# A two-layer block on one core: attention scores over 64 rows with keys masked for four heads, four gate banks, and later zero fills

## The chip, the cores and the metric

The kernel runs on one core of one Trainium2 chip. The time is the device time of one execution in microseconds (us); lower is better. "Before" is the median of 3 runs.

## What is computed

The input x has 32 sequences of 32 tokens, each of 256 features (1024 tokens in all). Two layers are added onto it:

```python
# layer 0: per-sequence matrices, causal attention only inside a modulation, gated FFN
h0   = einsum('bct,bcd->bdt', x, weights[cond])            # 32 x 32 matrix per sequence
attn = attention(rmsnorm(h0, ln1_w), Wq, Wk, Wv, Wo)       # 16 heads of 16, causal over 32 tokens
mod  = 0.1 * tanh(attn @ A)                                # rank 16
h    = rmsnorm(h0, ln2_w)
gate = silu(h @ W_in.T + mod * (h @ A) @ B)
x    = x + h0 + (gate * (h @ W_up.T)) @ W_down.T
# layer 1: adapter per sequence, then a mixture of 16 experts (top 4) and a shared FFN
h1   = x @ W.T + adapter_delta(x, idx)
x    = x + sum_of_top4_experts(h1) + sigmoid(h1 @ sg) * shared_ffn(h1)
```

## The kernel before, in words

The program is written out by hand: each engine has its own list of instructions, and semaphores join them. Nothing is scheduled by a planner; the order in the text is the order on the engine.

Tokens lie in 8 tiles of 128 (4 sequences each); most products run over halves of 512 tokens. Weights and activations of the large products are split into a high and a low part, and `product` (L1344) makes three matmuls of each pair.

**Attention.** For each half the products for k, q and v are made (`qk`, `values`). ScalarE and VectorE copy k out of PSUM (`keep_k`, L667 and L1015) into `kx`, in 2 copies, each with the rows of every second head set to zero. The attention runs in 8 steps, one per tile u (`attention`, L1430). A step is the product of probabilities and values of tile u-2 (`pv`, L1414, 32 small matmuls), then the scores of tile u (`scores`, L1394): 16 small matmuls of 32 x 32 put the causal mask into four PSUM banks (L1404), and 32 matmuls of 32 rows and 32 columns with 64 moving columns add the scores (L1410). VectorE takes the maximum and subtracts it (`shift`), sums (`sums`), transposes (`turn`) and joins the two heads of a pair (`odd_heads`), ScalarE makes the exponentials and copies the even heads, GpSimd normalizes (L550) and makes low parts of weights. In every step VectorE's order is shift(u), turn(u-1), odd_heads(u-2), sums(u); TensorE waits ahead of step u for shift(u-1) and odd_heads(u-3), and in `pv` for turn(u-2). Between steps TensorE has other products: qk(1,1), qk(1,0), values(1), the product of Wo and A (L1483), and from step 4 on two units of h @ W_up.T (`up_unit`) per step, copied out by ScalarE (`keep_up`, L682).

**Modulation and gate.** After the last step come attn @ A' (L1495), h @ A, the last two up units, and the gate: 16 units, each a base product into one PSUM bank (`gate_base`) and one correction matmul (L1538) that uses `m_stack`. `m_stack` is written by VectorE (L1086, L1087) and ScalarE (L759). ScalarE applies silu (L787) and rounds the product with up (L781), VectorE multiplies (L1103) and makes the low part (L1097), and `down(f)` (L1540) uses two units. Units 0 to 3 have the banks 7, 4, 2, 3 and later ones 6 and 7 in turn; as down writes banks 0 to 3, down(0) waits for four silus (L1545).

**Transfers.** SyncE issues nearly all loads in one list: inputs and layer-0 weights, then zeros into slots_d (the expert slots, 47 tiles of 128 rows of 265 numbers) and sum_d (three sums of 1152 x 256) from the tile `fill` (L441, L445), then the shared-FFN weights after the last up unit, layer 1's weights and the expert weights e_gu (L476) after `mod_mm`, and dnB, dnB_raw and ramp after the last gate unit. GpSimd scatters into slots_d (L606) from 180 us on and adds into sum_d (L622) from 236 us on.

## Time and profile before

| | us |
|---|---|
| median of 3 runs | 353.87 (352.08 to 355.49) |
| the profiled execution | 348.27 |
| its span, first to last instruction | 346.5 |
| TensorE busy (matmuls; weight loads) | 303.1; 263.3 |
| VectorE, ScalarE, GpSimd busy | 221.4, 180.7, 154.6 |
| mean granted TensorE clock | 0.964 |

The profile is one execution. Its matmul times are pipelined (a matmul's own duration is longer than the distance to the next), so distances between starts are what counts. "issue" marks time in which an engine waited for nothing that the profile shows. Part 3 of the page counts the packets of each transfer queue: q8 instruction has 25 packets and 0.41 MB, q14 instruction 13 packets and 0.11 MB.

### The profile page before, as it was taken

The page shows a single profiled execution, that of the slowest core. Times are in us where ns is not written, and L with a number is a line of the kernel's source. Part 1 is how long each engine was busy: PE and PEld are TensorE (multiplying, and loading weights), DVE is VectorE, ACT ScalarE, POOL GpSimd, SP SyncE. Part 2 cuts the span into 40 slices and gives each one's busy share as a digit, 9 for nine tenths or more (in the row PEclk, how much of TensorE's full clock was granted, in tenths as well). Part 3 has the DMA queues.
Part 4 walks back from the last instruction along what each step waited for, and adds up shares of the span by engine and source line. Part 5 has one row for each costly group of instructions (what it writes and reads, how often), then busy time and mean ns, then how long its engine had stood idle before and what let it go on. Part 6 is the DMA issues. An engine that isn't in the chain of part 4 may idle for free.

```text
span 346.5 us, 8149 instructions
## 1 busy us (share of the span) xinstructions
PE 303.1 (87%) x2905; PEld 263.3 (76%) x2905; DVE 221.4 (64%) x611; ACT 180.7 (52%) x396; POOL 154.6 (45%) x124
## 2 busy tenths in 40 slices
PE   0899777799996999989879999789999999999970
PEld 0468565577685989879658889759999999999860
DVE  3585667375226347669495588857676677666956
ACT  1354551565355354566645556546666666666600
POOL 3600133265100025270027777565677777777700
PEclk9999698999998999999999999989999999999995
DMA  4388999000059900470005432925787888788793
GB/s 146 104 309 265 317 318 347 9 4 4 2 156 315 373 6 2 93 152 0 1 10 163 149 125 99 330 67 105 109 144 128 125 133 133 127 137 128 108 344 123
DMA packets 46754, 49.47 MB, mean 143 GB/s; under 512 B 4908, under 2 KB 45036, under 8 KB 46716
## 3 DMA queue, kind: packets, MB, share of 16 engines
q1 hardware_dynamic: 38588, 38.71, 37.0%
q0 software_dynamic: 8128, 10.25, 18.6%
q8 instruction: 25, 0.41, 0.5%
q14 instruction: 13, 0.11, 0.1%
HBM read 27.86 MB, written 21.07 MB: 141 GB/s over the span
## 4 chain that ended last, share of the span: by engine, by line
PE 56%; issue 13%; DMA 12%; POOL 8%; DVE 8%; ACT 2%; POOLq 0%; SPq 0%; DVEq 0%; ACTq 0%
PE bank L1348 21%; PE quad L1348 19%; POOL slots_d L606 7%; DMA sum_d<-y,dest 3%; DMA slot_rows<-slots_d 3%; PE quad L1670 3%; DMA sums_in<-sum_d 2%; DMA slots_d<-rows,slot 2%; PE quad L1410 2%; PE quad L1424 2%; DVE g_sb L1103 2%; PE bank L1706 1%; PE bank L1707 1%; PE quad L1715 1%; DMA wgath<-in_cond_w,cond_rows 1%
## 5 line engine op out<-in xcount | busy, mean ns | idle before, releaser
L622 POOL DMA_INDIRECT sum_d<-y,dest x44 | 68.7, 1561 | 26.5 <-issue 10.9
L606 POOL DMA_INDIRECT slots_d<-rows,slot x32 | 33.2, 1038 | 12.8 <-issue 9.5
L1348 PE MATMUL quad<-e_gu_h,e_in_h 128*128 x94 | 34.5, 367 | 0.9 <-DVE e_in_l L1269 0.9
L1348 PE MATMUL quad<-e_gu_h,e_in_l 128*128 x94 | 30.3, 322 | 0.0
L1348 PE MATMUL quad<-e_gu_l,e_in_h 128*128 x94 | 30.3, 322 | 0.0
L550 POOL TENSOR_TENSOR ex<-ex,rtotal 128x512 f32<-128x512 f32 x8 | 10.2, 1270 | 43.9 <-DVE rtotal L1044 43.9
L892 ACT ACTIVATE sil<-quad 128x176 f32<-128x176 f32 x47 | 14.9, 318 | 26.1 <-PE quad L1348 26.1
L1269 DVE TENSOR_TENSOR e_in_l<-quad,e_in_h 128x256 fp32r<-128x256 f32 x47 | 19.8, 424 | 11.9 <-ACT e_in_h L888 11.5
L1275 DVE TENSOR_TENSOR act<-sil,quad 128x128 f32<-128x128 f32 x47 | 13.5, 288 | 19.7 <-ACT sil L892 18.8
L900 ACT ACTIVATE y<-bank,wd 128x256 f32<-128x256 f32 x44 | 20.9, 474 | 6.9 <-PE bank L1707 6.9
L1097 DVE TENSOR_TENSOR act_l<-g_sb,act_h 128x512 fp32r<-128x512 f32 x16 | 11.1, 694 | 17.8 <-PE quad L1348 10.2
L781 ACT ACTIVATE act_h<-g_sb 128x512 fp32r<-128x512 f32 x16 | 10.1, 631 | 22.9 <-DVE g_sb L1103 22.9
L1348 PE MATMUL quad<-wd_h,act_h 128*128 128x256 f32 x64 | 19.0, 297 | 2.8 <-ACT g_sb L787 2.8
L1103 DVE TENSOR_TENSOR g_sb<-g_sb,up 128x512 f32<-128x512 f32 x16 | 15.3, 956 | 7.1 <-issue 6.3
L1282 DVE TENSOR_TENSOR actT_l<-bank,actT_h 128x256 fp32r<-128x256 f32 x47 | 19.6, 418 | 0.0
L1670 PE MATMUL quad<-consts,slot_rows 128*128 128x128 f32 x94 | 18.4, 279 | 1.0 <-DMA slot_rows<-slots_d 0.8
L888 ACT ACTIVATE e_in_h<-quad 128x256 fp32r<-128x256 f32 x47 | 17.7, 378 | 2.7 <-PE quad L1670 2.6
L1348 PE MATMUL quad<-wd_l,act_h 128*128 128x256 f32 x64 | 18.8, 293 | 0.0
L1348 PE MATMUL quad<-wd_h,act_l 128*128 128x256 f32 x64 | 18.7, 292 | 0.0
L1348 PEld LDWEIGHTS quad<-e_gu_h,e_in_h 128*128 128x128 f32 x94 | 17.6, 188 | 1.4 <-issue 1.1
L574 POOL TENSOR_TENSOR sgu_l<-sgu,sgu_h 128x512 fp32r<-128x512 f32 x2 | 2.6, 1292 | 35.5 <-ACT sgu_h L765 35.5
L911 ACT ACTIVATE actT_h<-bank 128x256 fp32r<-128x256 f32 x47 | 17.8, 379 | 0.3
(339 smaller groups left out, 1035.5 us busy)
## 6 DMA issues: line engine op xcount, KB each, us to landing
slot_rows<-slots_d SPq DMA_DIRECT2D x47, 132.5 KB
e_gu<-in_e_gu SPq DMA_DIRECT2D x8, 704.0 KB, 9.4
slots_d<-fill SPq DMA_DIRECT2D x5, 1060.0 KB, 12.4
sum_d<-fill SPq DMA_DIRECT2D x3, 1152.0 KB, 13.0
dnA<-in_e_dn SPq DMA_DIRECT2D x2, 1024.0 KB, 8.6
sums_in<-sum_d SPq DMA_DIRECT2D x2, 1024.0 KB, 7.1
sgu<-in_s_gu SPq DMA_DIRECT2D x10, 128.0 KB, 2.3
res<-in_x SPq DMA_DIRECT2D x2, 512.0 KB, 4.2
```

Source lines behind the costliest of these rows:

```text
L606: pool.indirect_dma_start(slots_d, bass.IndirectOffsetOnAxis(slot[:, i * TOPK + k:i * TOPK + k + 1], 0), rows[:, i, :], None, bounds_check ...
L622: pool.indirect_dma_start(sum_d[s % SUMS], bass.IndirectOffsetOnAxis(dest[:, s:s + 1], 0), y[:, s % RING, :], None, bounds_check=TOK + P - ...
L888: A(e_in_h[:, s % 2], bank[2 + s % 2][:, 0:D].rearrange("p (k n) -> p k n", k=KC), ACT.Copy).then_inc(r_hi, 1)
L892: A(sil[:, s % 2], bank[s % 2][:, 0:IM], ACT.Silu).then_inc(r_sil, 1)
L900: A(y[:, r, :], bank[6 + s % 2][:, 0:D], ACT.Copy, scale=wd[:, s:s + 1]).then_inc(r_y, 1)
L911: A(actT_h[:, s % 2], bank[4 + s % 2][:, 0:2 * P], ACT.Copy).then_inc(r_act_hi, 1)
L1103: V.tensor_tensor(g_sb[:, i % 3, :], g_sb[:, i % 3, :], up[:, i // 2, half(i % 2)], ALU.mult).then_inc(act_ready, 1)
L1269: V.tensor_tensor(e_in_l[:, q], bank[2 + q][:, 0:D].rearrange("p (k n) -> p k n", k=KC), e_in_h[:, q].bitcast(F32), ALU.subtract).then_inc ...
L1275: V.tensor_tensor(act[:, q, 0:P], sil[:, q, 0:P], bank[q][:, IM:IM + P], ALU.mult)
L1282: V.tensor_tensor(actT_l[:, q], bank[4 + q][:, 0:2 * P], actT_h[:, q].bitcast(F32), ALU.subtract).then_inc(r_actT, 1)
L1348: ins = MM(out, a_, b_, start=start and j == 0, stop=stop and j == len(parts) - 1, **kw)
L1670: ins = TR(bank[2 + s % 2][:, P * k:P * k + P], slot_rows[:, s % RING, P * k:P * k + P], I)
```

## The change

- Keys are masked for four heads: `kx` holds four copies instead of two, each with every fourth head's rows kept (`four_of`). ScalarE and VectorE each write 4 x 512 columns per half instead of 2 x 512. The tile moves behind `attnT`.
- The causal mask goes in with one matmul of the whole array per bank (4 instead of 16), and the scores are 16 matmuls of 64 rows and 32 columns with 128 moving columns (instead of 32 of 32 rows with 64). `pv` reads the transposed probabilities at other columns; its number of matmuls stays.
- The gate uses four banks in turn (7, 4, 5, 6). Two bases are issued ahead of their corrections instead of four; unit i waits for the silu of unit i-4; down(0) has no wait for silu any more.
- ScalarE copies m_stack before the last two `keep_up` and before it loads the table for silu.
- The fill of slots_d waits for the last `pv` instead of the hidden state and the load of W_down; the fill of sum_d moves behind the loads of dnB, dnB_raw and ramp.

```diff
--- before.py
+++ after.py
@@ -54,7 +54,7 @@
 
 def const_columns():
     at = 0
-    for name, n in (("ident", P), ("batch_of", 4), ("head_of", 8), ("pair_of", 2), ("causal", 32), ("adapter_of", 1),
+    for name, n in (("ident", P), ("batch_of", 4), ("four_of", 4), ("pair_of", 2), ("causal", 32), ("adapter_of", 1),
                     ("before", P), ("iota_e", EXP), ("tile_edge", TILES),
                     ("iota_s", SLOT_TILES), ("token", TILES), ("spare", 1), ("low_row", 1)):
         CONSTS[name] = (at, n)
@@ -76,7 +76,7 @@
 
     put("ident", np.eye(P))
     put("batch_of", p[:, None] // SEQ == np.arange(4)[None])
-    put("head_of", p[:, None] // HD == np.arange(8)[None])
+    put("four_of", p[:, None] // HD % 4 == np.arange(4)[None])
     put("pair_of", p[:, None] // HD % 2 == np.arange(2)[None])
     put("causal", np.where(np.arange(SEQ)[None] <= p[:, None] % SEQ, 0.0, NEG))
     put("adapter_of", p[:, None] // RANK)
@@ -178,8 +178,8 @@
         zone_a = top[0]
         qT = sb("qT", [P, KC, TOK])
         v_sb = sb("v_sb", [P, TILES, D])
-        kx = sb("kx", [P, KC, 2, TOK])
         attnT = sb("attnT", [P, BATCH, KC, SEQ])
+        kx = sb("kx", [P, KC, 4, TOK])
         zone_b = top[0] = zone_a + 6 * 8 * TOK
         top[0] += 2 * HEADS * P * 4
         ex = sb("ex", [P, 3, 512])
@@ -380,7 +380,7 @@
 
         def gate_bank(i):
 
-            return (7, 4, 2, 3)[i] if i < 4 else 6 + i % 2
+            return (7, 4, 5, 6)[i % 4]
 
         def up_bank(i):
             return 4 + (i + 1) % 4
@@ -434,16 +434,11 @@
 
 
             sp.wait_ge(zero_set, 2)
-            sp.wait_ge(hid_ready, TILES)
-            sp.wait_ge(ld_down, 16)
+            sp.wait_ge(pv_ready, TILES)
             for s in range(0, SLOT_TILES, 8):
                 n = min(8, SLOT_TILES - s)
                 sp.dma_start(slots_d[s * P:(s + n) * P, :].rearrange("(s p) c -> p s c", p=P),
                              spread(fill[:], 1, n)).then_inc(filled, 16)
-
-            for a in range(SUMS):
-                sp.dma_start(sum_d[a].rearrange("(s p) d -> p s d", p=P),
-                             spread(fill[:, 0:D], 1, TILES + 1)).then_inc(sum_zeroed, 16)
 
             def load_sgu(f):
 
@@ -492,6 +487,9 @@
             load_dnB(dnB[:, EXP // 2:], EXP // 2)
             load_dnB(dnB_raw[:], 0)
             sp.dma_start(ramp[:], t["ramp_b"]).then_inc(ld_cond, 16)
+            for a in range(SUMS):
+                sp.dma_start(sum_d[a].rearrange("(s p) d -> p s d", p=P),
+                             spread(fill[:, 0:D], 1, TILES + 1)).then_inc(sum_zeroed, 16)
             for f in range(2, len(SHC)):
                 sp.wait_ge(sgu_mm, 2 * f - 2)
                 load_sgu(f)
@@ -666,8 +664,8 @@
 
             def keep_k(h):
                 act_e.wait_ge(k_mm, 2 * h + 2)
-                for e in range(2):
-                    ins = A(kx[:, 1, e, half(h)], bank[qk_bank(h, 1) + 1][:, :], ACT.Copy, scale=K["pair_of"][:, e:e + 1])
+                for e in range(4):
+                    ins = A(kx[:, 1, e, half(h)], bank[qk_bank(h, 1) + 1][:, :], ACT.Copy, scale=K["four_of"][:, e:e + 1])
                 ins.then_inc(kx_act, 1)
 
             def keep_q(h):
@@ -750,13 +748,12 @@
             for h in range(2):
                 act_e.wait_ge(mod_mm, h + 1)
                 A(thm[:, half(h)], bank[h][SEQ * h:SEQ * h + RANK, :], ACT.Tanh).then_inc(mod_act, 1)
-            for i in range(2 * TILES - 2, 2 * FC):
-                keep_up(i)
-            A(warm[:, 2:3], K["ident"][:, 0:1], ACT.Silu)
             act_e.wait_ge(m_zero, 1)
             for h in range(2):
                 act_e.wait_ge(m_ready, h + 1)
                 A(m_stack[64:64 + RANK, half(h)], m_sb[:, half(h)], ACT.Copy).then_inc(mod_act, 1)
+                keep_up(2 * FC - 2 + h)
+            A(warm[:, 2:3], K["ident"][:, 0:1], ACT.Silu)
 
             def high_parts(i):
 
@@ -1014,8 +1011,8 @@
             qkv_low(2)
             def keep_k(h):
                 dve.wait_ge(k_mm, 2 * h + 1)
-                for e in range(2):
-                    ins = V.tensor_scalar(kx[:, 0, e, half(h)], bank[qk_bank(h, 1)][:, :], K["pair_of"][:, e:e + 1], None, ALU.mult)
+                for e in range(4):
+                    ins = V.tensor_scalar(kx[:, 0, e, half(h)], bank[qk_bank(h, 1)][:, :], K["four_of"][:, e:e + 1], None, ALU.mult)
                 ins.then_inc(kx_dve, 1)
 
             def keep_v(g):
@@ -1400,15 +1397,15 @@
                     pe.wait_ge(kx_dve, u // 4 + 1)
                 group = [slice(SEQ * j, SEQ * j + SEQ) for j in range(4)]
                 for j in range(4):
+                    MM(quad[:, j, 0:P], ident_b[:], spread(causal_b[:], 1, 4), start=True, stop=False,
+                       skip_group_check=True)
+                for c in range(KC):
                     for b4 in range(4):
-                        MM(quad[group[b4], j, 0:P], ident_b[group[j], group[j]], spread(causal_b[group[j], :], 1, 4),
-                           start=True, stop=False, skip_group_check=True)
-                for c in range(KC):
-                    for j in range(4):
-                        for b4 in range(4):
+                        for r in range(2):
+                            heads = slice(P // 2 * r, P // 2 * r + P // 2)
                             at = slice(P * u + SEQ * b4, P * u + SEQ * b4 + SEQ)
-                            ins = MM(quad[group[b4], j, 2 * SEQ * c:2 * SEQ * c + 2 * SEQ], qT[group[j], c, at],
-                                     kx[group[j], c, :, at], start=False, stop=True, skip_group_check=True)
+                            ins = MM(quad[group[b4], 2 * c + r, 0:P], qT[heads, c, at], kx[heads, c, :, at],
+                                     start=False, stop=True, skip_group_check=True)
                 ins.then_inc(scored, 1)
 
             def pv(u):
@@ -1423,7 +1420,7 @@
                         for b4 in range(4):
                             ins = MM(quad[group[j], b4, P:2 * P].rearrange("p (e c q) -> p e c q", e=2, c=KC)[:, :, c, :],
                                      v_sb[group[b4], u, P * c + SEQ * j:P * c + SEQ * j + SEQ],
-                                     exT[group[b4], u % 2, P * j + 2 * SEQ * c:P * j + 2 * SEQ * c + 2 * SEQ],
+                                     exT[group[b4], u % 2, 2 * P * c + 2 * SEQ * j:2 * P * c + 2 * SEQ * j + 2 * SEQ],
                                      start=True, stop=True)
                 ins.then_inc(pv_ready, 1)
 
@@ -1511,16 +1508,16 @@
 
                 if i < 2:
                     pe.wait_ge(up_ready, 2 * FC - 1 + i)
-                elif i == 4:
+                elif i < 4:
                     pe.wait_ge(m_ready, 2)
-                elif i > 4:
-                    pe.wait_ge(silu_ready, 1 if i == 5 else i - 1)
+                else:
+                    pe.wait_ge(silu_ready, i - 3)
                 f, h = i // 2, i % 2
                 at = slice(P * f, P * f + P)
                 product(bank[gate_bank(i)][:, :], [(wg_h[:, k, at], wg_l[:, k, at]) + hT_half(h)[k] for k in range(KC)],
                         stop=False)
 
-            for i in range(4):
+            for i in range(2):
                 gate_base(i)
 
             def gate_unit(i):
@@ -1541,8 +1538,6 @@
                 if f % 2 == 0:
                     pe.wait_ge(wgd_lo, 4 if f < 4 else f // 2 + 3)
                 pe.wait_ge(act_lo, 2 * f + 2)
-                if f == 0:
-                    pe.wait_ge(silu_ready, 4)
                 for i in range(TILES):
                     at = slice(P * i, P * i + P)
                     ins = product(bank[i // 2][:, D * (i % 2):D * (i % 2) + D],
@@ -1553,8 +1548,8 @@
                 if f < FC - 1:
                     ins.then_inc(down_f, 1)
 
-            for i in range(4):
-                gate_mod(i)
+            gate_mod(0), gate_mod(1)
+            gate_unit(2), gate_unit(3)
             for f in range(FC):
                 if f + 2 < FC:
                     gate_unit(2 * f + 4), gate_unit(2 * f + 5)
```

## Rows read from the trace of the kernel before

**Rows 1.** Chain of waits, 30 to 75 us: start us, us, what.
```profile
32.76 2.95 PE bank L1348 x12
...
36.20 2.34 issue
...
39.48 5.42 PE bank L1348 x12
...
50.20 2.87 issue
...
55.64 2.75 PE bank L1348 x6
...
67.40 2.18 issue
```

**Rows 2.** Timeline of TensorE: start us, us, engine, line, operation, tiles, count.
```profile
53.07 0.48 PE L1424 MATMUL quad<-exT,v_sb 32*32 32x64 f32 x33 [2.87 <-issue]
53.35 0.39 PE L1404 MATMUL quad<-causal_b,ident_b 32*32 32x128 bf16 x16
53.52 0.88 PE L1410 MATMUL quad<-kx,qT 32*32 32x64 f32 x64
54.33 1.31 PE L1483 MATMUL bank<-a_raw,wo 128*128 128x16 f32 x8
...
59.48 0.50 PE L1348 MATMUL bank<-hT_h,wu_h 128*128 128x512 f32 x1 [1.10 <-issue]
```

**Rows 3.** Stages: window, us; busy PE, PEld, DVE, ACT, POOL; clock, DMA share, GB/s.
```profile
29.50:60.50 31.00, 24.52 (x534) 19.54 (x533) 21.48 (x34) 14.24 (x24) 7.18 (x5) 0.83 1.04 320
...
39.00:45.00 6.00, 6.00 (x65) 4.22 (x56) 4.05 (x6) 1.38 (x4) 1.93 (x1) 0.52 1.11 317
...
70.30:74.85 4.55, 4.55 (x159) 3.61 (x157) 3.42 (x6) 2.98 (x5) 2.31 (x2) 1.00 0.03 7
...
109.77:114.32 4.55, 4.55 (x25) 4.55 (x26) 1.99 (x4) 2.23 (x4) 0.00 (x0) 0.64 1.04 382
```

**Rows 4.** DMA queues, all packets of 38.55 to 43.2 us: packets, MB, share.
```profile
q1 hardware_dynamic: 1414, 1.48, 110.9%
```

**Rows 5.** DMA queues, 43.2 to 43.4 us.
```profile
q8 instruction: 1, 0.02, 35.6%
```

**Rows 6.** DMA queues, all packets of 69.58 to 70.8 us.
```profile
q8 instruction: 1, 0.02, 6.8%
```

**Rows 7.** Timeline of TensorE, mask and scores of step 6 and the next product.
```profile
73.89 0.32 PE L1404 MATMUL quad<-causal_b,ident_b 32*32 32x128 bf16 x13
74.00 0.88 PE L1410 MATMUL quad<-kx,qT 32*32 32x64 f32 x64
74.81 0.50 PE L1348 MATMUL bank<-hT_h,wu_h 128*128 128x512 f32 x1
```

**Rows 8.** Groups by form, 30 to 125 us: count, busy us, mean ns, idle before.
```profile
L1036 DVE TENSOR_REDUCE peak<-quad 128x16 f32<-128x512 f32 x8 | 5.5, 692 | 16.0 <-PE quad L1410 16.0
...
L1032 DVE TENSOR_TENSOR b_stack<-b_raw,b_stack 16x1024 fp32r<-16x1024 f32 x1 | 2.0, 1967 | 0.0
```

**Rows 9.** Timeline of ScalarE ahead of the gate.
```profile
99.57 1.15 ACT L759 ACTIVATE m_stack<-m_sb 16x512 fp32r<-16x512 f32 x2
103.11 0.60 ACT L787 ACTIVATE g_sb<-bank 128x512 f32<-128x512 f32 x1 [2.39 <-PE bank L1538]
```

**Rows 10.** Timeline of TensorE: first corrections of the gate, start of down(0).
```profile
102.69 0.62 PE L1538 MATMUL bank<-m_stack,b_stack 128*128 128x512 f32 x2
...
109.77 0.55 PE L1348 MATMUL quad<-wd_h,act_h 128*128 128x256 f32 x1 [2.84 <-ACT g_sb L787]
```

**Rows 11.** Timeline of VectorE: masked keys of the first half, and its next work.
```profile
25.74 1.40 DVE L1018 TENSOR_SCALAR kx<-bank,consts 128x512 f32<-128x512 f32 x2
29.66 1.29 DVE L986 TENSOR_TENSOR hT_l<-quad,hT_h 128x512 fp32r<-128x512 f32 x2 [2.51 <-ACT hT_h L650]
```

**Rows 12.** Timeline of ScalarE: first reads of e_gu.
```profile
147.14 3.50 ACT L794 ACTIVATE e_gu_h<-e_gu 128x704 fp32r<-128x704 f32 x5
```

## The prediction, made before the change was run

> **What bounds the kernel now.** I read the chain of waits first, limited to the attention stretch, then TensorE's timeline inside it, then the table by stage, the DMA queues of short windows, and last the timelines of ScalarE and VectorE ahead of the gate products.
>
> The chain of 30 to 75 us lies wholly on TensorE, and a fifth of it is "issue": long pieces of 2.34, 2.87 and 2.18 us [rows 1] and one of 1.10 [rows 2], 8.5 us together, beside two short ones (0.5 us). Nothing the program waits for ends them. They come at equal distances in the program. From the resumption at 53.07 to the one at 59.48 TensorE ran 33 + 16 + 64 + 8 matmul records and the 6 of one up unit [rows 2]; each record has its own weight load, so 254 instructions. The page's part 3 has 25 instruction packets of 0.41 MB, 16 KB each, which is 256 instructions of 64 bytes. So TensorE runs out of its page of program and waits for the next.
>
> Two things make that happen. First density: one attention step issues 32 small products of 128 records in about 1.5 us, with weight loads 288 instructions, more than a page. Second the transfer queues: from 29.5 to 60.5 us they are full (share 1.04, 320 GB/s) [rows 3], after that nearly empty [rows 6]. That traffic is the zero fill of slots_d and sum_d. After the resumption at 38.55 no instruction packet appears for 4.65 us among the fills [rows 4]; it comes at 43.2 [rows 5]. After the resumption at 69.58, queues empty, the packet is there by 70.8 [rows 6]. With full queues a page comes some 3 us later. The idle time also costs clock: from 39 to 45 us the granted clock is 0.52, the 1.2 GHz level instead of 2.4 [rows 3], and twelve 512-column products take 5.42 us instead of 2.95; the six after the second stall take 2.75 [rows 1], about 1.4 too many. So the low clock costs 3.9 us on top of 9.0 us idle. Without idle time a later step takes 4.55 us, all of it TensorE, with VectorE busy for 3.42 [rows 3].
>
> The second place is ahead of the first down product. ScalarE finishes its table load, the two m_stack copies and then waits for the gate's first product until 103.11 [rows 9]; VectorE stands the same way. Four gate bases are issued before any correction product, so the first finished gate comes late, and down(0) starts at 109.77 after 2.84 us of idle TensorE [rows 10], then runs at a mean clock of 0.64 for 4.55 us [rows 3].
>
> **The change part by part.**
> *Scores.* In records: causal 16 becomes 4 (full height), scores 64 become 32. With loads that is 88 instructions less in each of 8 steps, 704 in all, nearly three pages. A step drops from 288 + 24 instructions to 200 + 24.
> Time of the matmuls themselves: now 16 mask records start within 0.18 us and 64 score records take 0.81 us to the next product's start at 74.81 [rows 7]. The mask becomes 4 records of 128 columns. A full-height record of 512 columns takes some 0.25 us (2.95 us for 12) [rows 1], so 128 columns take 0.06 and the mask 0.23. The 32 score records of 128 columns would take 32 x 0.06 = 1.8 us one after another, 0.9 with the two row halves side by side, and 0.3 if they only start as close as now (8 to 13 ns). The mask row shows starts 11 ns apart for 128 columns each [rows 7], so tiles that share a row group do overlap; I take 0.45. Two more changes of array form come in (32 rows to full, full to 64): the present change at 74.81 comes 0.14 us after the last score started, so I take 0.12 each. Per step: 0.23 + 0.45 + 0.24 = 0.92 against 0.99. I count zero; the ends are -0.2 and +1.4 us per step.
> The Trainium skill (TensorEngine Tiling, Key Properties) says changing the tiling mode drains TensorE, and its speedup table gives 2x for 64 rows against 4x for 32. By that rule the scores would take the 0.9 us of two halves side by side. This is the second rival below.
> *Keys.* Each half writes four masked copies instead of two, on ScalarE and VectorE alike. VectorE does two in 1.40 us at 25.74 and is then idle for 2.51 us before 29.66 [rows 11]; the added 1.4 us lies in that gap (ScalarE has the same gap). If it did not, values(0) would wait at most 1.4 us. The second half is not covered; it is in the walk below.
> *Fills moved.* The slots fill (6.4 MB) waits for the last attention product, the sums fill (3.7 MB) goes behind the dnB and ramp loads. So pages arrive fast in the attention stretch. Queued behind the slots fill on SP are sgu, sdn, the layer-1 weights and e_gu, 7.3 MB. Together 13.7 MB at 320 GB/s [rows 3] is 43 us: from about 78 to 121. ScalarE first reads e_gu at 147.14 [rows 12], 133 after the gains below, so the cover is 12 us; if it were gone, each us late would cost one. Sums are first needed by the first send, 80 us later. Zero.
> *Walk of the attention stretch* from 32.8 (first product after scores(0)) to the step that starts at 73.24. Step by step: scores(1) end at 36.6 and qk(1,0) at 39.5; VectorE copies keys (four passes now) until 38.5, shifts scores(1) (two) until 39.95 and turns step 0 until 40.65, so TensorE waits 1.1. Values(1) end at 45.4; VectorE has had half of wu_l and step 2, and odd heads of 0 come at 46.2: 0.8. The first two up units end at 52.0, odd heads of 1 at 52.4, after v and wu_l: 0.4. The next pair ends at 57.1; VectorE has had the 1.97 us split of b_stack [rows 8], and odd heads of 2 come at 58.3: 1.2. Step 6 then starts at 63.1, with TensorE as the bound again, against 73.24: -10.1 us. So of the 12.9 us of idle time and low clock some 3.5 come back as waits for VectorE (the sum by parts, -9.4, and the walk differ by 0.7, its rounding). At one position (the page that ends in step 7) the request comes late again, a stall of 1.9 us, which I count by half: -9.2.
> *Gate.* Two bases, then their corrections: the correction comes at 102.69 now [rows 10], after four bases of 1.36 us (six products of 0.227), so the bases begin at 97.25; after two of them it comes at 99.97, 2.7 us earlier. For this the m_stack copies must not stand behind the table load; they are moved ahead of it, and end by 97.3. Silu(0) starts 2.7 us earlier, at 100.4. TensorE does the same six gate units until 106.8, by when act_low(1), 4.8 us behind silu(0), is done: down(0) starts 3.0 us earlier, without idle time, so at 2.4 GHz in 4.55 x 0.64 = 2.9 us. -4.6 us. Later rounds are TensorE's own work and don't change; four banks instead of two loosen their wait on ScalarE. If the clock gain doesn't come: -3.0.
> Sum: -9.2 - 4.6 = -13.8 us. The profiled execution has 348.27 us (span 346.5), so 334.5. The median of the runs shown is 353.87, 1.6% above it; taking the same difference off it gives **340.1 us**. Everything from x1 on is shifted, not changed.
>
> **The rivals.**
> 1. Stalls stay: page waits are not caused by density and queues, or new ones arise at other positions. For it: one 2.18 us stall came with empty queues [rows 1]. Against: it came in a step of 288 instructions. Only the gate gain is left: 353.87 - 4.6 = 349.3. The Trainium skill (Runtime: NRT & Kernel Launch, Instruction fetch mechanics) says a page crossing is "mostly hidden"; by that rule the idle time has another cause and would stay. The trace disagrees so far: the stalls lie 254 instructions apart.
> 2. Scores of 64 rows run at half the overlap: 0.9 instead of 0.45, and each added change of form waits for the last record to end (0.23 us, an estimate from the 0.88 us that 64 records last when their starts span 0.67): 1.6 us against 0.99, some +5 us over eight steps: 345. Against: the mask records [rows 7] overlap within a row group.
> 3. Slower: fewer, lighter matmuls and the waits of 1.0 to 1.7 us for VectorE keep the clock at the low level in the whole stretch. Seen once: 39 to 45 us. Place: the eight product groups from qk(1,0) to the pair ahead of step 8, each +2.5 us (5.42 against 2.95) [rows 1]: +20, less 13.8: 360. It decides from idle pieces as long as those of 2.3 us; my walk has none, and a gap of 2.18 us left the clock up.
> 4. More than forecast: the runs without profile, 1.6% slower, have longer stalls, which go too: 336.
>
> **How the numbers follow.** Forecast (336 to 344) 0.62; rival 1 0.10; rival 2 0.12; rival 3 0.04; rival 4 0.12. 1% of the time (3.5 us) is about what can be told from no change. Forecast, 2 and 4 are all faster by more; of rival 1 half. So faster 0.90, same 0.06, slower 0.04. Range: down to 334 for rival 4 and the lower score bound, up to 347 for rival 2 with one stall left.
>
> **What would show it.** Right: in the chain of 30 to 65 us no "issue" piece over 1 us save one; VectorE-ended waits in their place; clock 1.0; down(0) within 1 us of the sixth gate unit and about 2.9 us long; the mask and scores of a step in under 1.1 us; slots_d fills from about 78 us and e_gu landed by 121. Wrong: stalls every 256 instructions as before, product groups of 5.4 us in attention, or e_gu read late by ScalarE.

## The result, and the profile after

The kernel after takes 334.00 us in the median of 10 runs (331.28 to 335.69), the kernel before 352.27 us in 10 runs beside them (346.29 to 355.49; the 353.87 above were three of these). The ratio is 0.9608, 95% interval 0.9543 to 0.9673: 18.3 us less by the medians. The ratios here and below leave out every run over 1.5% longer than the fastest of its kernel beside it (seven of these ten of before, and the profiled run of d3 below), so that 0.9608 stands for 13.6 us only, from 347.3 to 333.7 by the means. The profiled execution of after has 333.96 us, span 332.2, against 348.27 and 346.5: 14.3 us less.

The page of the kernel after, its parts 1 to 4 (slices of part 2 are 8.3 us):

```profile
PE 297.8 (90%) x2553; PEld 259.2 (78%) x2553; DVE 225.7 (68%) x615; ACT 182.0 (55%) x400; POOL 157.9 (48%) x124
...
PEclk9999999999999999999999999699999999999996
DMA  4374000009999908950144329328878887788793
...
q8 instruction: 22, 0.36, 0.5%
...
PE 48%; DVE 15%; DMA 12%; POOL 9%; issue 9%; ACT 5%; POOLq 0%; SPq 0%; ACTq 0%; DVEq 0%
```

352 matmul records less and three instruction packets less (25 before), as counted in the prediction. (Each small f32 matmul of the program stands in the traces as two records, so the 16 score matmuls of a step are 32 records, and the 32 of before were 64.) The transfer queues are nearly empty in slices 5 to 9 (33 to 75 us) and full in 10 to 14 (75 to 116); the granted clock is up from 19 to 210 us, to the end of the scatter.

The chain of waits of the kernel after, 32 to 71 us (start us, us, what):

```profile
32.24 3.00 PE bank L1345 x12
35.27 2.42 ACT kx L668 x4
37.69 1.68 ACT wu_h L697 x2
...
51.78 1.97 DVE b_stack L1029
...
54.55 0.57 issue
...
56.39 0.84 PE quad L1421 x43
...
58.16 2.94 PE bank L1345 x12
61.10 0.79 PE quad L1421 x46
61.89 0.33 PE quad L1400 x4
62.22 0.60 PE quad L1407 x32
62.81 2.95 PE bank L1345 x12
65.76 0.79 PE quad L1421 x46
```

Beside [rows 1]: none of the "issue" pieces of 2.34, 2.87 and 2.18 us is left (the longest is 0.57 and is VectorE's), and twelve 512-column products take 2.94 to 3.00 us, not 5.42. From 35.3 to 56.4 us the chain runs over ScalarE and VectorE, from there on over TensorE alone, in steps of 4.66 us (61.10 to 65.76). What TensorE waited for from 29.5 to 80 us, by the view of waits (total, times, longest):

```profile
PE quad L1421 <- DVE attnT L1051: 1.0, 1, 1.0
PE quad L1421 <- DVE ex L1034: 1.0, 1, 1.0
```

And the same windows as in [rows 3]: a stretch, one step, and down(0):

```profile
39.00:45.00 6.00, 4.94 (x139) 4.39 (x146) 5.51 (x10) 5.80 (x11) 1.94 (x1) 1.00 0.01 3
60.95:65.65 4.70, 4.70 (x113) 3.45 (x112) 3.45 (x7) 4.11 (x7) 3.66 (x3) 1.00 0.01 3
...
94.77:97.64 2.87, 2.87 (x25) 2.86 (x24) 2.17 (x4) 1.27 (x3) 0.00 (x0) 1.00 1.12 215
```

From 39 to 45 us the granted clock is 1.00 (2.4 GHz) where it was 0.52, and the DMA share 0.01 where it was 1.11; down(0) takes 2.87 us at 1.00 instead of 4.55 at 0.64.

The gate, first ScalarE's timeline:

```profile
84.72 0.63 ACT L754 ACTIVATE m_stack<-m_sb 16x512 fp32r<-16x512 f32 x1
...
86.07 1.28 ACT L756 ACT_TABLE_LOAD   x1
...
88.40 0.60 ACT L784 ACTIVATE g_sb<-bank 128x512 f32<-128x512 f32 x1 [0.83 <-PE bank L1535]
```

and TensorE's:

```profile
87.97 0.62 PE L1535 MATMUL bank<-m_stack,b_stack 128*128 128x512 f32 x2
...
94.77 0.28 PE L1345 MATMUL quad<-wd_h,act_h 128*128 128x256 f32 x1
```

These answer to [rows 9] and [rows 10]: copies before the table load, the correction after two bases, and down(0) straight behind the last correction, without the 2.84 us wait.

Where the time went, by three markers of the timelines: the first product with A' (the end of attention), the last part of x1 (the end of layer 0's gated FFN), and the end of the span.

| us | attention until | then until x1 | rest | span |
|---|---|---|---|---|
| before | 89.8 | 62.1 | 194.6 | 346.5 |
| after | 77.8 | 57.4 | 197.1 | 332.2 |
| difference | -12.0 | -4.7 | +2.5 | -14.3 |

The start of attention moves a little from execution to execution: the first score matmul of the 14 profiled kernels comes between 31.6 and 32.2 us. From it to the end of attention before took 58.0 us and after 46.2.

### The profile page after: what moved, and what is told of

Its sections match the earlier page's. It is cut to its first block, busy times and chain, and to the rows that moved or that the text cites. A ratio compares the mean times of both kernels' runs of the same rounds, so it can differ in the third digit from the quotient of the medians.

```text
span 332.2 us, 7453 instructions
## 1 busy us (share of the span) xinstructions
PE 297.8 (90%) x2553; PEld 259.2 (78%) x2553; DVE 225.7 (68%) x615; ACT 182.0 (55%) x400; POOL 157.9 (48%) x124
## 4 chain that ended last, share of the span: by engine, by line
PE 48%; DVE 15%; DMA 12%; POOL 9%; issue 9%; ACT 5%; POOLq 0%; SPq 0%; ACTq 0%; DVEq 0%
PE bank L1345 18%; PE quad L1345 18%; POOL slots_d L604 8%; DMA slot_rows<-slots_d 4%; PE quad L1665 3%; DMA sum_d<-y,dest 3%; DVE g_sb L1100 2%; DMA sums_in<-sum_d 2%; DMA slots_d<-rows,slot 2%; DVE dnA_l L1301 1%; PE quad L1421 1%; PE bank L1701 1%; PE bank L1702 1%; PE bank L1689 1%; PE bank L1690 1%
## 5 line engine op out<-in xcount | busy, mean ns | idle before, releaser
L604 POOL DMA_INDIRECT slots_d<-rows,slot x32 | 34.5, 1079 | 12.8 <-issue 9.5
L1665 PE MATMUL quad<-consts,slot_rows 128*128 128x128 f32 x94 | 19.5, 291 | 2.1 <-DMA slot_rows<-slots_d 2.0
L1345 PE MATMUL quad<-wd_h,act_h 128*128 128x256 f32 x64 | 18.2, 284 | 0.3 <-DVE act_l L1094 0.3
L1345 PEld LDWEIGHTS quad<-e_gu_l,e_in_h 128*128 128x128 f32 x94 | 18.2, 194 | 0.0
L1345 PE MATMUL quad<-wd_l,act_h 128*128 128x256 f32 x64 | 18.1, 283 | 0.0
L1345 PEld LDWEIGHTS quad<-e_gu_h,e_in_l 128*128 128x128 f32 x94 | 18.0, 192 | 0.0
```

The costliest lines, as they stand in the source:

```text
L604: pool.indirect_dma_start(slots_d, bass.IndirectOffsetOnAxis(slot[:, i * TOPK + k:i * TOPK + k + 1], 0), rows[:, i, :], None, bounds_check ...
L1345: ins = MM(out, a_, b_, start=start and j == 0, stop=stop and j == len(parts) - 1, **kw)
L1665: ins = TR(bank[2 + s % 2][:, P * k:P * k + P], slot_rows[:, s % RING, P * k:P * k + P], I)
```

## The experiments

The change has three parts that can be made alone: the fills (F), the scores with the keys (S), the gate with the m_stack copies (G). Each was undone in the kernel after and made alone in the kernel before. The diffs below show the main lines of each edit and leave out the rest of the same part. The medians are of 4 runs each, and the ratios are to the runs of before beside them, so they compare only within one of these groups; the kernel before had 352.66 us (7 runs) beside a1 to a3 and b1, 351.99 (7) beside b2, b3, c1 and d1, 354.42 (7) beside a4, c2, d2 and d3.

### Undoing one part

Fills early again (a1_early_fills: slots and sums filled where they were), scores and keys of before (a2_old_scores: 16 mask matmuls of 32 x 32, 32 score matmuls, two key copies), gate, waits and m_stack order of before (a3_old_gate):

```diff
-            sp.wait_ge(pv_ready, TILES)
+            sp.wait_ge(hid_ready, TILES)
+            sp.wait_ge(ld_down, 16)
...
+            for a in range(SUMS): ...
```

> The changed kernel with both zero fills back at their early place. My theory (a page of program comes some 3 us later among the fills): a page then needs about 6.5 us from request to resumption, the 180 instructions behind the request take 3 to 4.5 us, so the first three or four pages of the attention stretch stall TensorE by 1 to 3 us each, partly under waits for VectorE: 3 to 6 us slower than the changed kernel, ratio to before 0.970 to 0.978. Rival (only the number of small instructions matters): no change, 0.961.

```diff
-                    MM(quad[:, j, 0:P], ident_b[:], spread(causal_b[:], 1, 4), ...)
+                    for b4 in range(4):
+                        MM(quad[group[b4], j, 0:P], ident_b[group[j], group[j]], ...)
...
-                for e in range(4):
+                for e in range(2):
```

> The changed kernel with the 32-row scores, small masks and two key copies of before. My theory: a step has 288 small instructions again, a page needs 3.3 us even with empty queues, so about one page in three stalls by 2 us, three in the stretch, and some are hidden: 2 to 6 us slower than the changed kernel, ratio 0.967 to 0.978. Rival (the empty queues alone remove the stalls, and the added key copies and changes of form cost): faster than the changed kernel by 1 to 2 us, 0.957.

```diff
-            return (7, 4, 5, 6)[i % 4]
+            return (7, 4, 2, 3)[i] if i < 4 else 6 + i % 2
...
-            for i in range(2):
+            for i in range(4):
                 gate_base(i)
```

> The changed kernel with the gate's banks and order and the m_stack order of before. My theory: 4.6 us slower, ratio 0.974; down(0) again some 2.8 us after the last gate unit and partly at the low clock. Rival (it follows work that would wait for VectorE and ScalarE anyway): under 2 us slower, 0.966.

### One part alone

The same edits the other way round, made in the kernel before: b1_late_fills, b2_new_scores, b3_new_gate.

```diff
+            sp.wait_ge(pv_ready, TILES)
-            sp.wait_ge(hid_ready, TILES)
-            sp.wait_ge(ld_down, 16)
```

> The kernel before with the two zero fills at their new places, nothing else. My theory: the instruction packets come about 1 us after the resumption everywhere; stalls shrink but stay in dense steps: 3 to 7 us faster than before, ratio 0.980 to 0.991. Rival (fills are hidden): same, 1.0. Other rival (fills are all of it): 0.965 to 0.970.

```diff
+                    MM(quad[:, j, 0:P], ident_b[:], spread(causal_b[:], 1, 4), ...)
-                    for b4 in range(4):
...
+                for e in range(4):
-                for e in range(2):
```

> The kernel before with the 64-row scores, whole-array masks and four key copies, fills early, old gate. My theory: fewer pages and pages that span a product pair, but each still comes some 3 us late among the fills: 3 to 8 us faster than before, ratio 0.977 to 0.991. Rival (changes of form and key copies eat it): same or slower, 1.0.

```diff
+            return (7, 4, 5, 6)[i % 4]
-            return (7, 4, 2, 3)[i] if i < 4 else 6 + i % 2
...
+            for i in range(2):
-            for i in range(4):
```

> The kernel before with the new gate banks and order and the new m_stack order alone. My theory: 4.6 us faster, ratio 0.987; first correction product 2.7 us earlier, down(0) 3.0 us earlier and 2.9 instead of 4.5 us long. Rival (no clock gain): 3.0 us, 0.9915.

Measured, all six, with TensorE's idle time of the kind "issue" up to the end of attention (pieces over 0.3 us):

| run | parts | issue pieces | attention until | then until x1 | rest | median | ratio to before (interval) |
|---|---|---|---|---|---|---|---|
| before | none | 2.34, 2.87, 1.10, 0.39, 2.18 | 89.8 | 62.1 | 194.6 | | |
| b1 | F | 2.42, 0.78 | 80.9 | 63.3 | 196.3 | 340.96 | 0.9687 (0.9507 to 0.9867) |
| b2 | S | 2.73 | 83.0 | 62.2 | 198.5 | 342.86 | 0.9725 (0.9648 to 0.9801) |
| b3 | G | 2.12, 3.26, 0.76, 2.06, 1.76, 1.01 | 91.2 | 57.4 | 198.2 | 348.57 | 0.9896 (0.9818 to 0.9974) |
| a3 | F, S | none | 78.0 | 62.0 | 195.1 | 337.25 | 0.9646 (0.9522 to 0.9770) |
| a1 | S, G | 2.39 | 82.8 | 57.3 | 196.2 | 338.28 | 0.9670 (0.9546 to 0.9794) |
| a2 | F, G | 2.14 | 80.5 | 57.4 | 197.1 | 336.93 | 0.9630 (0.9497 to 0.9762) |
| after | F, S, G | none | 77.8 | 57.4 | 197.1 | 334.00 | 0.9608 (0.9543 to 0.9673) |

Three things follow. First, the gate is a term of its own: with G the middle stretch is 57.3 to 57.4 us, without it 62.0 to 62.2 (63.3 in b1, whose clock stayed low for longer there), whatever the attention before it does. Second, F and S are not additive. Alone they bring the end of attention 8.9 and 6.8 us earlier, together 11.8 to 12.0. Each alone leaves one long stall and its low clock; only both leave none. b1 was expected to gain 3 to 7 us and gained 11.7 by the medians; its ratio lies in the range of its rival that the fills are all of it (0.965 to 0.970), but its trace still has a stall of 2.42 us. b2 was expected to gain 3 to 8 us and gained 9.1. a1 and a2 fell into their ranges (4.3 and 2.9 us slower than after), but with one long stall each, not the three or four that were expected. Third, the rest of the program varies by 4 us from run to run without visible relation to the parts (194.6 to 198.5), and the one execution that was profiled of before lies at its short end. Each trace is one execution, so a difference of a few tenths of a us between two of them proves nothing.

What one stall costs is seen in the chain of waits of a2:

```profile
50.91 0.44 PE quad L1407 x26
51.35 2.14 issue
53.49 0.49 PE quad L1407 x23
53.98 5.42 PE bank L1345 x12
```

and by the window table of a1 (columns as in [rows 3]), for 6 us from its resumption at 47.82:

```profile
47.85:53.85 6.00, 6.00 (x80) 4.84 (x81) 4.55 (x10) 1.08 (x3) 2.04 (x2) 0.58 1.11 282
```

In a1 the granted clock is 0.58 there. In a2 2.14 us of idle time, and behind them twelve products that take 5.42 instead of 2.95 us, are 4.6 us. The stall covers waits for VectorE (a2 has 0.2 us of them, after 2.0), which leaves 2.8; a2's attention ends 2.7 us later than that of after. The wait of 1.0 us near 40 us that after has for VectorE is the price of the two added key copies: a2 and b1, with two copies, don't have it.

The wait itself: in a1, with the queues full of fills, no instruction packet appears from 35.8 to 45.2 us. The DMA queues of that stretch, all packets, have one line:

```profile
q1 hardware_dynamic: 2571, 2.68, 109.5%
```

The next instruction packet came at 45.3 us. In the kernel after, where TensorE stood at the same instruction (it starts its third step at 40.0 us in both), it came at 41.3. So full queues delayed it by 4.0 us, and TensorE ran dry at 45.4.

Empty queues are no promise, though. b1 has the fills out of the way, and for the 4.3 us behind its resumption at 54.13 its queues carry one packet, of another queue (54.1 to 58.4 us, all packets):

```profile
q14 instruction: 1, 0.01, 0.8%
```

The packet of q8 that TensorE needed came at 58.5, 4.4 us after the resumption, and the one that ended the stall of 2.42 us, at 51.3, was 2.8 us behind the point where the page before ended (48.5). In a2 they came 2.9 and 4.5 us behind (51.0 and 58.0), and in the kernel before the page behind the stall of 2.18 us came at 67.2, 4.3 us after the resumption at 62.87, with queues as empty. The other pages of a2 and b1 up to 80 us took 0.6 to 1.6 us. What delays a packet when the queues are empty is not shown.

What the traces do show is where the pieces lie. Counted in the records of TensorE (matmuls, weight loads and semaphore instructions), all 19 "issue" pieces from 0.17 us on that the timelines of the matmuls in before, b1, b2, b3, a1 and a2 have from 29 us to the end of attention end at instructions that are whole multiples of 256 apart. b3 has five such distances in a row; two of them by the table by stage (columns as in [rows 3]; the missing one or two are semaphore instructions, which it doesn't count):

```profile
46.28:53.47 7.19, 6.43 (x128) 5.96 (x127) 5.71 (x9) 1.51 (x3) 2.35 (x2) 0.63 1.11 280
64.09:71.08 6.99, 5.97 (x127) 4.38 (x128) 3.42 (x6) 3.48 (x6) 1.05 (x1) 0.76 0.02 6
```

And each of them ends 2.2 to 2.8 us after a packet of q8. So a stall is the time from one page's end to the packet, plus about 2.5 us, less the time that the 256 instructions between take. Late packets raise the first term; a denser program lowers the last: up to the end of attention TensorE takes 3.0 to 4.5 us for 256 instructions in before (at 2.4 GHz), and in after 4.8 to 9.0, waits for VectorE included.

In b3, whose attention stretch is that of before, the stalls came at other instants and in other sizes (10.97 us of them against 8.88), and attention ended 1.4 us later. The sum of the stalls is a number of the execution, not of the program alone. By the medians b3 gained 3.4 us where 4.6 were expected.

### Is a late page enough?

a4_sums_early: only the sums fill (3.7 MB) at its old place, the slots fill late.

```diff
+            sp.wait_ge(hid_ready, TILES)
+            sp.wait_ge(ld_down, 16)
+            for a in range(SUMS): ...
             sp.wait_ge(pv_ready, TILES)
```

> The kernel after, with only the sums fill (3.7 MB) put back to its old place ahead of the attention products, the slots fill (6.4 MB) left late. At the rate the full queues show, it occupies the transfer queues for about 12 us from 29.5 to 41. Theory (a page costs time only when it is asked for among fills): one page, the one asked for near 30 us, lands some 3 us late (near 35 instead of 32.0), the one asked for near 40 is hardly late; the later ones stay a microsecond behind their trigger. One stall of 1 to 2.4 us at most near 40 to 48, attention ends at 79 to 81 us (77.8 after, 82.8 with both fills early), and the time is 335 to 337. Rival (any fill in the stretch is as bad as both): attention ends at 82.8, time 338.3 as with both fills early. Other rival (the volume that lies in front of the expert loads matters, not the pages): 334 or less.

335.67 us (335.14 to 336.80), ratio 0.9482 (0.9408 to 0.9557) against a before of 354.42; attention until 78.2, 0.4 us later than in after, all of it there at the first score matmul (32.0 instead of 31.6). TensorE has no "issue" piece in the attention stretch, and its two waits for VectorE are those of after, 1.0 us each. The time lies in the expected 335 to 337, but not for the expected reason.

The expected stall of 1 to 2.4 us did not come, though the packet did come late: at 36.0 us instead of 32.0, as in a1 (35.5). The next one was there at 41.7; the fill had kept the queues full until 41.0. So a page that is 4 us late costs nothing at the first place: the pages there are 9.3 us of TensorE apart (32.0 to 41.3), further on 5 to 6 (41.3, 46.8, 52.0, 57.8). A late page makes a stall only where TensorE is through with the page before it sooner than that: at the second place of a1 and b2, and at the first already in the denser program of before (2.34 us at 36.2). Program with 312 instructions a step stalls with empty queues too (b1, a2), but there as well behind late packets. Of the 1.7 us that the median lies above that of after, attention's end explains 0.4; the rest of its span is 198.6 us, long by the table above.

### The scores' form

c1_small_mask: the kernel after with 16 mask matmuls of 32 x 32 again, the scores left at 64 rows.

```diff
-                    MM(quad[:, j, 0:P], ident_b[:], spread(causal_b[:], 1, 4), ...)
+                    for b4 in range(4):
+                        MM(quad[group[b4], j, 0:P], ident_b[group[j], group[j]], ...)
```

> The changed kernel with the mask in 16 small matmuls again, scores of 64 rows. It has 24 more instructions per step and one change of form less. My theory: a step's mask and scores take 0.05 to 0.2 us less, but pages fill faster (248 instead of 224 instructions a step): within 1.5 us of the changed kernel, 0.957 to 0.965. Rival (density is all): a stall of 2 us comes back, 0.967.

334.22 us (333.62 to 334.89), ratio 0.9498 (0.9426 to 0.9570); attention until 77.5. One step in TensorE's timeline:

```profile
61.12 0.80 PE L1422 MATMUL quad<-exT,v_sb 32*32 32x64 f32 x60
61.70 0.23 PE L1401 MATMUL quad<-causal_b,ident_b 32*32 32x128 bf16 x2
...
62.02 0.67 PE L1408 MATMUL quad<-kx,qT 64*32 64x128 f32 x32
62.62 0.50 PE L1345 MATMUL bank<-hT_h,wu_h 128*128 128x512 f32 x1
```

The same step in after:

```profile
61.03 0.85 PE L1421 MATMUL quad<-exT,v_sb 32*32 32x64 f32 x64
61.82 0.40 PE L1400 MATMUL quad<-causal_b,ident_b 128*128 128x128 bf16 x4
62.15 0.67 PE L1407 MATMUL quad<-kx,qT 64*32 64x128 f32 x32
62.74 0.50 PE L1345 MATMUL bank<-hT_h,wu_h 128*128 128x512 f32 x1
```

And its start in before, ahead of the lines in [rows 7]:

```profile
73.24 0.80 PE L1424 MATMUL quad<-exT,v_sb 32*32 32x64 f32 x60
73.82 0.23 PE L1404 MATMUL quad<-causal_b,ident_b 32*32 32x128 bf16 x2
```

By the distances between starts, in us (a whole step runs from `pv` to `pv`):

| | `pv` to first mask | first mask to first score | first score to next product | whole step |
|---|---|---|---|---|
| before: 32-row scores, small masks | 0.58 | 0.18 | 0.81 | 4.55 |
| c1: 64-row scores, small masks | 0.58 | 0.32 | 0.60 | 4.46 |
| after: 64-row scores, whole-array masks | 0.79 | 0.33 | 0.59 | 4.66 |

The scores at 64 rows save 0.21 us, and 0.14 of it goes to their start behind the masks. The whole-array masks cost 0.2 us, all of it ahead of them: small masks start among the last matmuls of `pv`, whole-array ones only behind them. Of the 0.2 us per step that c1 gains over after, 1.6 us in eight steps, 0.6 arrive at the end of attention (45.7 us from the first score matmul instead of 46.2): TensorE waited 2.7 us for VectorE instead of 2.0. The median doesn't show that. 12 more matmuls a step brought no stall back (one "issue" piece of 0.2 us).

### Which wait limits the stretch now

d1_order moves ScalarE's split of W_up (`up_high`) behind exp(1) and VectorE's low half of b_stack (`adapter_low`) from step 3 to step 6.

```diff
             keep_k(1)
-            up_high()
             exp(1)
+            up_high()
...
-                if u == 3:
+                if u == 6:
                     adapter_low()
```

> The changed kernel with two moves in the attention stretch: ScalarE's split of W_up behind exp(1) instead of ahead of it, and VectorE's split of A and B in step 6 instead of step 3. The changed kernel's chain shows 1.68 us of the one and 2.2 us of the other as the work that ended last. If TensorE follows VectorE there, as my walk says: 2 to 4 us faster than the changed kernel, ratio 0.950 to 0.956. Rival (TensorE's own work or a page is next in line): under 1 us, 0.959.

337.37 us (335.65 to 339.58), ratio 0.9599 (0.9510 to 0.9688): 3.4 us slower than after where 2 to 4 us faster were expected. The end of attention (79.8 instead of 77.8) shows 2.0 of it, and 0.5 of these were there at the first score matmul (32.0 instead of 31.6), so the edit cost 1.5. TensorE's wait for the joined heads:

```profile
PE quad L1421 <- DVE attnT L1051: 2.6, 2, 1.7
```

ScalarE's timeline shows why. Its exponential came no earlier (39.81; it waits for VectorE's shift), but the split, the queries and the adapter now stood between it and the even heads:

```profile
39.81 0.63 ACT L686 ACTIVATE ex<-ex 128x512 f32<-128x512 f32 x1 [1.66 <-DVE ex L1034]
40.35 2.18 ACT L697 ACTIVATE wu_h<-wu,norm_w 128x1024 fp32r<-128x1024 f32 x2
...
44.85 1.06 ACT L705 ACTIVATE b_stack<-b_raw 16x1024 fp32r<-16x1024 f32 x1
45.93 0.47 ACT L692 ACTIVATE attnT<-quad,consts 128x256 f32<-128x256 f32 x1
```

The even heads came at 45.93 instead of 43.82 us, and a new wait of 1.68 us at 47.0 followed. The exchange had opened 1.66 us of idle ScalarE that `up_high` had filled. The two runs after that take the edit apart:

```diff
-                if u == 3:
+                if u == 6:
                     adapter_low()
```

> The kernel after, with VectorE's low half of the adapter's b_stack (1.97 us) moved from step 3 to step 6 of the attention walk. In the trace of the kernel after TensorE waits for VectorE twice, 1.02 us near 40.0 and 1.03 us near 56.4, and the second of these waits has that split ahead of it on VectorE. Theory: the wait at 56.4 goes, a wait of at most 0.9 us comes near 72 (as in the run that moved it together with the split of W_up), attention ends 0 to 1 us earlier than 77.8, time 333 to 334. Rival (VectorE is a common bound over the stretch, its work only moves): attention ends at 77.8 to 78.5 and the time is 334 to 335.

```diff
             keep_q(1)
-            adapter_high()
             even_heads(0)
             exp(2)
+            adapter_high()
```

> As the run before, and on ScalarE the adapter's high half goes behind exp(2), so that the even heads of step 0 and exp(2) come some 1.5 us earlier. Theory: the waits at 40.0 and 56.4 are of the chain ScalarE (k, W_up, exp) and VectorE; taking the adapter's halves out of the first three steps takes off 1 to 1.5 us: attention ends at 76.3 to 77, time 332.5 to 333.5. Rival: VectorE's total over a step is the bound, the even heads are never waited for, and it equals the run before within 0.5 us. Worse case: VectorE's low half waits for ScalarE's high half, so nothing moves there either.

(d3_both_late has both edits.) d2 takes 332.75 us (331.43 to 334.37), ratio 0.9412 (0.9337 to 0.9487); d3 337.00 (331.90 to 337.65), 0.9442 (0.9321 to 0.9563). In the trace of d2 the wait at 56.4 is gone and one of 0.87 us stands at 70.2, behind the moved split:

```profile
65.59 1.97 DVE b_stack L1029
...
70.19 0.84 PE quad L1421 x43
```

Attention ends at 77.6 instead of 77.8, within the 0 to 1 us of the theory by its letter, but the wait only moved, from 1.03 us at 56.4 to 0.87 at 70.2, as the rival said. The median of d2 lies 1.25 us below that of after, but 1.1 us more than the stretch explains, and the intervals overlap, so no gain is claimed. d3 has the same two waits. It is 0.6 us later from the first score matmul on (32.2 instead of 31.6), and from there to the end of attention it takes 46.1 us as d2 does: the earlier even heads weren't waited for. In its profiled run the rest took 200.0 us.

### Did the m_stack copies have to move?

c2_mstack_late puts the copies back behind the table load; the order of the gate products stays.

```diff
+            for i in range(2 * FC - 2, 2 * FC):
+                keep_up(i)
+            A(warm[:, 2:3], K["ident"][:, 0:1], ACT.Silu)
             act_e.wait_ge(m_zero, 1)
...
-                keep_up(2 * FC - 2 + h)
-            A(warm[:, 2:3], K["ident"][:, 0:1], ACT.Silu)
```

> The kernel after, with ScalarE's two m_stack copies put back behind its table load, the issue order of the gate products left new. My step said that the copies have to move for the correction to come two bases earlier. Theory: ScalarE ends the copies some 2 us later (its table load of 1.3 us and two gelu evictions go ahead), the first correction product waits for them by 0.5 to 1.5 us, down(0) starts 0.5 to 1.5 us later behind the last pair of mlp_up, time +0.5 to +1.5 us against the kernel after. Rival (TensorE's two bases end later than the copies anyway): markers from silu(0) on within 0.2 us of the kernel after, time the same.

334.09 us (333.37 to 336.25), ratio 0.9455 (0.9378 to 0.9533); attention until 78.3, then 58.1 us until x1 instead of 57.4. ScalarE's timeline:

```profile
86.54 1.28 ACT L753 ACT_TABLE_LOAD   x1
...
88.05 1.15 ACT L757 ACTIVATE m_stack<-m_sb 16x512 fp32r<-16x512 f32 x2
```

The copies end at 89.2, the correction that should have started at 88.45 (behind its last base product) starts at 88.78 and the second waits for the second copy (until 89.2), so that the next base starts at 89.60 instead of 88.90, and down(0) comes 17.7 us after the end of attention instead of 17.0. The step is right and its size 0.7 us; the median doesn't show it.

## Why the prediction was right, and where it wasn't

The forecast was 340.1 us in a range of 334 to 347, with 13.8 us to gain; measured were 334.0 us, 18.3 less by the medians and 14.3 less in the profile, against which the sum was made.

Both agreements hold luck. 334.0 is the lowest value of the range, and what the range gave as reasons for its low end, longer stalls in the runs without profile and cheap scores, is not shown to have brought the time there. The 14.3 us lie close to 13.8 because two errors cancel: attention and gate gained 16.7 us, 2.9 more than forecast, and the part behind x1 lost 2.5 that were put at nothing.

*Stalls every 256 instructions (right).* All pieces named went, at the distances that were counted, and the page's instruction packets fell by the three that were predicted. Both levers are needed, as b1, b2 and a3 show together: a long stall comes with denser program even where the queues are empty (b1, a2) and with full queues even in the lighter program (a1, b2), and none is left where both are mended. Rival 1 (stalls stay) is out. One reading behind it was too simple: "with full queues a page comes some 3 us later" compared one page of each kind, and the page behind the stall of 2.18 us came just as late with empty queues (67.2, 4.3 us after the resumption at 62.87). That the density works through the instruction count alone is argued: the four key copies of the lighter program also bring waits for VectorE, which give pages time. But the three pages of after from 57 to 75 us, where TensorE waits for nothing, are 4.8 to 7.2 us apart and don't stall either. The Trainium skill (Runtime: NRT & Kernel Launch, Instruction fetch mechanics) says that crossing a page is "mostly hidden": that holds in the kernel after, where ten pages came by 115 us without a stall, and fails in the kernel before, where five crossings cost 0.39 to 2.87 us each and a sixth 0.17.

*The residual stall in step 7 (wrong).* Counted at half of 1.9 us; there was none. The step expected the page request of step 7 to come late again. Pages came at 57.8, 62.5, 67.4 and 75.0, one per step, within 1 us of the end of the page before, and were in time. +0.95 us.

*The walk of the waits (half right).* "TensorE waits 1.1" at 40.65 was 1.02 at 40.0; 1.2 at 58.3 was 1.03 at 56.4; the 0.8 at 46.2 and 0.4 at 52.4 did not come. The order was right and the pieces on VectorE were taken too long, a little in each step: turn(0) was done at 39.93 (walk: 40.65), the odd heads of 0, 1 and 2 at 44.80, 50.53 and 56.28 (walk: 46.2, 52.4, 58.3), by VectorE's timeline:

```profile
39.23 0.70 DVE L1047 STREAM_TRANSPOSE exT<-ex 128x512 f32<-128x512 f32 x1
...
44.32 0.48 DVE L1051 SCALAR_TENSOR_TENSOR attnT<-quad,consts,attnT 128x256 f32<-128x256 f32 x1
...
50.05 0.48 DVE L1051 SCALAR_TENSOR_TENSOR attnT<-quad,consts,attnT 128x256 f32<-128x256 f32 x1
...
55.80 0.48 DVE L1051 SCALAR_TENSOR_TENSOR attnT<-quad,consts,attnT 128x256 f32<-128x256 f32 x1
```

Step 6 started at 61.1, not at 63.1: the largest error of the sum, 2.0 us. Of these 0.5 were there where the walk begins (the first product behind scores(0) started at 32.24, [rows 1] have 32.76).

*The scores' form (right within its bounds).* "I count zero; the ends are -0.2 and +1.4": a step grew from 4.55 to 4.66 us. Mask and scores together, first mask to next product, took 0.92 us in after and 0.99 in before, the two numbers of the sum. That is partly luck: the sum holds 0.12 us for the change of form ahead of the masks, and that change lies outside this stretch; what grew is `pv`, whose tail no longer has the masks beside it (0.79 us to the first mask instead of 0.58). The 32 records took 0.60 us, between the 0.45 taken and the 0.9 of half overlap; masks and the change behind them took 0.33, where 0.35 were taken. The price of rival 2 (0.6 us a step) did not come: it is out. The Trainium skill (TensorEngine Tiling, Key Properties) says that a change of mode drains TensorE. The trace agrees in kind: the first whole-array mask starts 0.15 us after the last `pv` matmul has started and the small ones among them, and this is worth 0.2 us a step.

So attention ends 12.0 us earlier instead of 9.2: 2.0 from the walk, 0.95 from the stall, -0.1 for the rest.

*Keys (right).* In the first half ScalarE's four copies ended at 26.7 us and it then stood idle for 1.8 us, and the first scores came at 31.6 us (31.9 before): no cost. In the second half they made the 1.0 us wait at 40.0, as the walk had it.

*Gate (right).* From the end of attention the first silu comes 10.6 us later instead of 13.3 (2.7 earlier, as worked out), down(0) 3.0 earlier, and it takes 2.87 us, not 4.55. -4.7 against -4.6. a3 and b3 take it off and put it on by the same amount, and a3 has the wait of 2.84 us and the clock of 0.67 in down(0) again. The medians show less of it (3.3 in a3 against after, 3.4 to 3.7 in b3 against before) with an interval that is as wide.

*Fills at nothing (right).* The slots fill was issued from 75.0 us, the queues were full until slice 14 of the page (116 us; forecast 121), and ScalarE first read e_gu at 130.4 (forecast 133):

```profile
130.43 3.50 ACT L791 ACTIVATE e_gu_h<-e_gu 128x704 fp32r<-128x704 f32 x5
```

*Everything behind x1 shifted, not changed (wrong by 2.5 us in the profiled executions).* 197.1 against 194.6. All the kernels run here have the same program there and lie between 194.6 and 198.6 (d3 at 200.0), so it is taken for variation: of the scatter by 1.3 us (42.7 in before, b2 and c1, 44.0 in all others, so both with early and with late fills) and of the expert loop. What makes it vary was not tried.

*The size by the medians.* The ratio stands for 13.6 us, close to the 13.8 of the forecast (by the same two errors as in the profile); the medians differ by 18.3, which is 4.5 more. Of the 4.5, 2.9 are the attention and gate named above (16.7 instead of 13.8). (The forecast time is 6.1 us too high: these 4.5, and 1.6 because the median it started from, 353.87, came down to 352.27 with more runs.) The other 1.6 us are what is left of 4.0, by which the median of before lies above its profiled execution, a quick one (in after the two are equal), once the 2.5 us behind x1 are taken off. Rival 4 said that the runs without profile have longer stalls; b3's 1.4 us later attention, with the same stretch, makes it possible, but the runs without a profile can't be looked into, so this stays open.

Rival 3 (clock low for the whole stretch) is out: waits of 1.0 us for VectorE left the clock at 2.4 GHz in all runs; none of the low stretches in attention came without an "issue" stall before it. The length that its reason names, 2.3 us against 2.18, doesn't hold as a border: the stall of 2.14 us in a2 was followed by a low stretch.

## What to carry to other kernels

Where TensorE idles with "issue" in the chain, count its instructions, weight loads included, between the resumptions: multiples of 256 point to pages of program. Here two levers worked, fewer instructions in the dense part and bulk transfers (zero fills) moved out of it; neither alone removed the last long stall. Gains of two edits that remove the same stalls don't add: run each alone and both. And before two pieces of an engine's list are exchanged, look whether the moved one had filled a wait: in d1 it had, and the attention stretch took 1.5 us longer.

## What the runs showed of the hardware that was not expected

- A page of instructions came 4 us later among full transfer queues (45.3 against 41.3, 36.0 against 32.0), and that cost 2.4 us of idle time at one place and nothing at another. Some pages came 2.8 to 4.5 us behind the end of the page before with empty queues as well (51.3 and 58.5 in b1, 67.2 in before).
- TensorE resumed 2.2 to 2.8 us after the page's packet, and always at a multiple of 256 instructions (19 pieces in six runs).
- Stalls of 2.1 to 2.7 us were followed by 6.8 us at 1.2 GHz (a1, a2, b2), one of 2.42 by 3.4 us (b1), and the one of 2.18 us in the kernel before by none; waits of 1.0 to 1.7 us for VectorE in after and d1 by none.
- 32 matmuls of 64 rows with 128 columns took 0.60 us up to the next product, 19 ns from one to the next; 64 matmuls of 32 rows with 64 columns took 0.81 us [rows 7], 13 ns each (both counted in records). The moving columns are the same in both.
- 16 small mask matmuls began 0.06 us before `pv`'s last matmul started; four of the whole array for the same mask began 0.15 us after it, and the step was 0.2 us longer.
